# Full attention: the two value halves of a block each one score earlier, and the turn of the maximum rows with them

### What is the reference?

```python
h = _layernorm(x, axis=-1) * (1 + ca) + sa
q, k, v = proj(Wq, bq), proj(Wk, bk), proj(Wv, bv)      # (4, 16, 1024, 8)
scores = jnp.einsum('bhqd,bhkd->bhqk', q, k) * scale
attn = jax.nn.softmax(scores, axis=-1)
ctx = jnp.einsum('bhqk,bhkd->bhqd', attn, v)
x = x + ga * (ctx @ Wo + bo)
# then: x + gb * FFN(h) with two layers of local attention
```

### What was edited?

Before, a block runs score, score, value half 0, score, score, value half 1. After, it runs score, value half 0, score, score, value half 1, score. In the second block of each half of the queries (`late` is false) both value halves stand together, before after the second score and now after the first. `TURN`, the slot of the score banks that the transposed maximum rows take, is `VALUES_AT + 20` and goes from 22 to 21, so the transpose again stands directly in front of value half 0. The order of scores and of first-pass matmuls among themselves is the same, as are the numbers of instructions.

```diff
@@ -454,7 +454,7 @@
     QT = CH // P
     BLOCKS = 2 * KT
     POS = QT * GH
-    VALUES_AT = 2
+    VALUES_AT = 1
     TURN = VALUES_AT + GH * 5
     SLOTS = KT * GH + 1
     LEAD = KT + 4
@@ -866,10 +866,10 @@
                                 weigh(n, 0)
                                 if not late:
                                     weigh(n, 1)
+                            if late and i == GH - 1:
+                                weigh(n, 1)
                             scores(g, j, n, i, final, first and j == 0)
                             next(ahead, None)
-                        if late:
-                            weigh(n, 1)
                         if final and n == FIRST_AT:
                             pe.wait_ge(max_taken, 2 * POS * NG * B)
                             pe.wait_ge(t["context_ready"], 1)
```

### What did one profiled run look like?

How to read it: one execution, slowest core, us unless ns; L and a number is a source line. 1 busy time by engine, 2 the same in 40 slices (tenths; PEclk the granted TensorE clock), 3 DMA queues, 4 the chain that set the end, 5 groups by cost and what they waited for, 6 DMA issues and landing times.

```text
span 1456.7 us, 32501 instructions
## 1 busy us (share of the span) xinstructions
PE 1376.3 (94%) x12926; PEld 603.0 (41%) x12926; DVE 1182.7 (81%) x1426; ACT 1113.2 (76%) x1954; POOL 562.0 (39%) x487
## 2 busy tenths in 40 slices
PE   7799999999999999999779999999999999999986
PEld 4212222222222222222445555555555555555552
DVE  5799999999999999982765777777777778778753
ACT  5449999999999999996546667776667776667753
POOL 4300010221011100111656656666666666665720
PEclk9769999999999999999989999999999999999998
DMA  3924211111121111101111111111111111110102
GB/s 98 316 100 148 46 46 40 54 55 38 38 55 54 38 38 33 33 16 46 45 39 30 30 31 24 38 31 30 31 38 24 38 31 31 33 35 23 31 1 58
DMA packets 52642, 71.57 MB, mean 49 GB/s; under 512 B 12004, under 2 KB 24078, under 8 KB 52366
## 3 DMA queue, kind: packets, MB, share of 16 engines
q1 hardware_dynamic: 52493, 69.50, 17.8%
HBM read 24.52 MB, written 23.33 MB: 33 GB/s over the span
## 4 chain that ended last, share of the span: by engine, by line
PE 80%; ACT 8%; issue 3%; SPq 3%; POOL 2%; DVE 2%; DMA 1%; POOLq 0%; ACTq 0%; DVEq 0%
PE ps_out L835 19%; PE ps_score L819 17%; PE ps_qk L1142 7%; PE ps_turn L1156 4%; PE ps_turn L1194 4%; PE ps_sim L1208 4%; PE ps_b L1239 4%; PE ps_a L1315 3%; PE ps_turn L1133 2%; SPq L81 2%; PE ps_sim L1178 2%; PE ps_turn L1222 2%; ACT probs L722 1%; ACT head_out L684 1%; PE ps_b L1273 1%
## 5 line engine op out<-in xcount | busy, mean ns | idle before, releaser
L750 DVE TENSOR_REDUCE row_max<-ps_max 128x1 f32<-128x1024 f32 x512 | 584.4, 1216 | 8.3 <-PE ps_max L794 7.8
L722 ACT ACTIVATE probs<-ps_score 128x512 f32<-128x512 f32 x1024 | 540.5, 597 | 30.9 <-PE ps_score L819 18.9
L794 PE MATMUL ps_max<-k_stack,q_stack 48*128 48x512 bf16 x1024 | 330.5, 396 | 9.1 <-DMA k_stack<-part_rows 5.0
L819 PE MATMUL ps_score<-q_stack,k_stack 51*128 51x512 bf16 x1024 | 316.8, 385 | 8.4 <-ACT probs L722 6.6
L835 PE MATMUL ps_out<-probs,v_slots 128*16 128x256 f32 x4096 | 314.7, 385 | 0.0
L1777 POOL TENSOR_TENSOR turned<-unit,table 128x1024 f32<-128x1024 f32 x64 | 151.0, 2359 | 265.7 <-DVE unit L1614 265.7
L617 POOL TENSOR_TENSOR max_parts<-zeros,row_max 128x16 bf16<-128x16 f32 x32 | 7.1, 223 | 512.4 <-DVE row_max L750 512.4
L819 PEld LDWEIGHTS ps_score<-q_stack,k_stack 51*128 51x128 bf16 x1024 | 68.3, 93 | 239.0 <-ACT probs L722 216.6
L1781 POOL TENSOR_TENSOR turn_sin<-unit,table 128x512 f32<-128x512 f32 x128 | 160.4, 1276 | 0.0
L1785 POOL TENSOR_TENSOR turned<-turned,turn_sin 128x1024 f32<-128x1024 f32 x64 | 151.2, 2362 | 5.0
L835 PEld LDWEIGHTS ps_out<-probs,v_slots 128*16 128x16 f32 x4096 | 70.8, 94 | 179.3 <-issue 90.2
(11 more groups left out here) (182 smaller groups left out, 2074.2 us busy)
## 6 DMA issues: line engine op xcount, KB each, us to landing
v_mix<-v_aug SPq DMA_DIRECT2D x128, 130.0 KB, 2.3
part_rows<-qk_parts SPq DMA_DIRECT2D x48, 256.0 KB, 5.8
head_rows<-head_out SPq DMA_DIRECT2D x32, 256.0 KB, 3.1
q_stack<-part_rows SPq DMA_DIRECT2D x32, 192.0 KB, 4.6
k_stack<-part_rows SPq DMA_DIRECT2D x32, 192.0 KB, 5.2
x_tok<-in_L_attn_x_dram SPq DMA_DIRECT2D x8, 256.0 KB, 2.8
q_stack<-max_rows SPq DMA_DIRECT2D x128, 3.0 KB
xa<-head_rows SPq DMA_DIRECT2D x4, 512.0 KB, 5.0
```

The lines of the kernel that those rows point to most:

```text
L722: nc.scalar.activation(probs[:, n % RING, h], ps_score[slot % BANKS][:, :], ACT.Exp, scale=ATT_SCALE).then_inc(bank_read, 1)
L750: nc.vector.tensor_reduce(row_max[:, c, h, q:q + 1], ps_max[k % 2][:, :, :].rearrange("p a k -> p (a k)"), AX.X, ALU.max).then_inc(max_tak ...
L794: mm = nc.tensor.matmul(ps_max[k % 2][:, half, :], t["q_stack"][rows, 2 * j + pair, q * P:(q + 1) * P], t["k_stack"][rows, 2 * j + pair, h ...
L819: nc.tensor.matmul(ps_score[slot % BANKS][:, :], t["k_stack"][rows, 2 * j + pair, k * P:(k + 1) * P], t["q_stack"][rows, 2 * j + pair, c * ...
```

### What were the times without the change?

| | before |
|---|---|
| median of 3 runs | 1459.38 us (1458.39 to 1460.66) |
| profiled execution, its own time | 1458.32 us |
| its span in the profile | 1456.7 us |
| TensorE (PE) busy | 1376.3 us, 94% |
| VectorE (DVE) busy | 1182.7 us, 81% |
| ScalarE (ACT) busy | 1113.2 us, 76% |
| GpSimd (POOL) busy | 562.0 us, 39% |
| first-pass matmuls, L794 | 1024, mean 396 ns |
| score matmuls, L819 | 1024, mean 385 ns |
| value matmuls, L835 | 4096 records, mean 385 ns |
| exponentials, L722 | 1024, mean 597 ns |
| maximum reductions, L750 | 512, mean 1216 ns |

### Did it help?

The kernel now needs 6.7% more time.

The kernel after the change takes 1556.59 us (median of 4 runs, 1555.55 to 1557.70) against 1458.89 us before (4 runs, 1457.47 to 1460.66). The ratio is 1.0669, 95% interval [1.0651, 1.0688]: 97.7 us slower. The profiled execution has a span of 1554.7 us.

What follows compares the result with a forecast made beforehand. The prediction took the loop through two ps_max buffers to bound the attention, TensorE waiting in order: 625 + 13 = 638 us against 548 before, about 88 us more. It gave 1546 us, range 1518 to 1570.

Steps and rivals of the forecast that it cites:

- 638 less 548: Attention's 488 first-pass tiles: 625 us plus 13 us after the change, against 548 us before; difference given as about 88 us.
- 1.28 us a tile: Loop through two ps_max buffers: 0.87 + 0.48 + 1.15 + 0.06 = 2.56 us for two tiles, more than 1.12 a tile.
- Where both value halves stand together, 0.43 us more: Blocks with both value halves inside one tile: 1.06 us against 0.63, 30 times, 13 us in all.
- 1.12 us a tile: VectorE's pace in the attention before the change, 89 tiles of maxima in 100 us; 488 tiles gave 548 us.
- The earlier turn as the rival: Transpose follows its last maximum by one score less; GpSimd's parts should still be in time in the slowed stream.
- The opposite way: Real latencies shorter than records, loop fits within 2.24 us, reordered stream keeps pace: about 1459 us; within 0.2% given 3%.

### Why was the prediction right, and where its sum was off?

The forecast was slower, 1546 us in a range of 1518 to 1570; measured were 1556.59 us against 1458.89 before. Direction, cause and range held. The rise was 97.7 us where 88 were given; the forecast's own terms, 638 less 548, make 90.

**The main cause.** A tile of maxima is two matmuls into one of two `ps_max` buffers. The change puts a value half between these two matmuls. The buffer's loop then is: first matmul, value half, second matmul (0.88 us), start of VectorE's reduction (0.45), reduction (1.22), first matmul of the next tile in this buffer (0.06): 2.61 us for two tiles, against 2.19 us of TensorE's own work for them and 2.28 us that they took in the kernel before (18.26 us for 16 tiles). The scores and value halves that the code issues behind the waiting matmul start behind it too, and with them the exponentials: ScalarE's time without work in front of them went from 30.9 to 121.8 us. Two runs show it from both sides. With the values and the turn left at their new places, but the first pass moved by one matmul so that tiles are whole (and the heads reordered, so that a score and its neighbour still use different rows), the kernel took 1462.75 us against 1460.18. With the tiles still split, but each reduction over half of its columns (0.69 us in place of 1.22, with half of the keys left out of the maxima), it took 1462.43 us. The 2 to 3 us that both keep were not traced to a cause.

**"1.28 us a tile" was too small.** The step took 1.15 us for the reduction, near the distance between two reductions back to back (584.4 us for 512, 1.14). That is right for an engine that works without a gap, but a loop pays from the start of a reduction to its end, 1.22 us. With 0.88, 0.45 and 0.06 for the other terms (0.87, 0.48 and 0.06 were used) the tile costs 1.305 us, over 488 tiles 12 us more than summed. The Trainium skill bears on this: Perfetto Trace Analysis, section Optimizing Scalar/DVE Operations, says that the fixed data-access part of such an operation shows in the profiled latency at about twice the time it keeps the engine busy, as the half with the write acknowledgement overlaps with the next instruction. The trace agrees that record and spacing differ: two reductions without a gap are 2.36 us, so the second began 1.14 us after the first, and each record is 1.22 us, 0.08 longer.

**"Where both value halves stand together, 0.43 us more" held.** That turn of the loop measured 3.05 against 2.61 us, 0.44 more. The transpose, also inside a tile, adds 0.17 us (2.78), which the sum had left out: 30 times, 5 us.

**The kernel before was counted at 1.12 us a tile** from 89 reductions in 100 us, some of them only in part inside (548 is 488 at that rate; 488 x 1.12 is 547). Over its attention it is 18.26 / 16 = 1.14 us, with the output copies and transposes in it, so 548 us should have been 557. (VectorE was at its own limit too: 28 reductions without a gap took 31.96 us, 1.14 us apart.) Put right, the terms are 90 + 12 + 5 - 9 = 98 us, against 97.7 measured. That the forecast came within 11 us of the measured time is in part luck, since these 9 us stood against the other errors.

**The earlier turn as the rival.** The forecast held that GpSimd's parts of the maxima would be there in time. In the kernel after they are, 30 times of 31: GpSimd began its last part at 406.43 us and the transpose ran at 407.01. Only the last transpose, where no first pass runs beside it any more, waited 0.8 us. The slowed stream was not needed for it: with the turn alone one score earlier in the old order the kernel took 1459.80 us against 1458.91, no difference.

**The opposite way**, that real latencies would be short enough for the loop to fit under TensorE's work, did not come about: the loop of 2.61 us is 0.42 over TensorE's 2.19 and 0.37 over the 2.24 that were named as the limit. It comes about when the reduction is halved: 2.08 us.

**A loop, not a toll.** With only the second value half of a block moved, 7 of 16 tiles are split, and the kernel took 1530.57 us, 71.7 us more than before, 73% of the full rise. A cost for each moved value half or each split tile would have given 43 to 46 us. One split tile in two already closes the loop of its buffer, and the rest of TensorE's stream waits in line behind it.

### What carries over to other kernels?

Where work is interleaved on an in-order engine, ask of each piece into which producer's unit it falls: a piece between units is free as long as the engine has the time, a piece within a unit holds that unit's buffer longer. Add up the buffer's loop (fill with everything issued in between, hand-over, full latency of the consumer, release) and compare it, divided by the number of buffers, with the engine's own time for a unit. Use the consumer's full record in that sum and not its spacing. And when two streams are interleaved to overlap on different rows of TensorE, moving one by a single step can lose most of what it was to gain: here it took a half of a group from 21.51 us to 21.12 only, and with the heads reordered as well to 18.37.

### What did the runs show of the hardware that was not expected?

- **A score and the first-pass matmul beside it overlap only on different rows.** With score and first-pass matmul on different halves of TensorE's rows both start together and a pair takes 0.22 us. With the first pass moved by one matmul and the old order of heads, half of the pairs shared their rows, the stretch from scores to scores was 1.31 us in place of 1.09, and the kernel took 1559.46 us though no tile was split (12.4 us of it by a low clock, below). With the heads' order changed to fit, 1462.75 us. The Trainium skill, TensorE: Matmul & The Clock Gate, section Part 3: Packing small matmuls — row/col tiling, says that matmuls in different tiles of the array run concurrently, and that they start and end in program order. The traces agree on the first, with four matmuls of two pairs starting at 411.43, 411.43, 411.65 and 411.66 us. On the order of starts the records of the clashing kernel differ: its two scores both start at 408.46 us, and the first-pass matmul that the code issues between them starts at 408.69.
- **TensorE's granted clock rose later when the pairs clashed.** Busy times by stretch of that run:

```profile
90.00:110.00 20.00, 19.69 (x95) 3.84 (x99) 12.47 (x11) 11.44 (x22) 1.10 (x5) 0.50 0.00 0
110.00:140.00 30.00, 29.56 (x195) 6.18 (x187) 19.05 (x17) 17.16 (x34) 1.11 (x5) 0.67 0.01 2
140.00:180.00 40.00, 39.13 (x370) 10.71 (x370) 36.74 (x31) 33.76 (x66) 1.82 (x8) 1.00 0.42 134
```

  The kernel after in the first two of these stretches:

```profile
90.00:110.00 20.00, 19.00 (x133) 4.23 (x135) 14.58 (x13) 13.95 (x27) 1.11 (x5) 0.72 0.01 1
110.00:140.00 30.00, 29.22 (x275) 7.68 (x267) 26.14 (x23) 24.61 (x48) 1.10 (x5) 1.00 0.27 89
```

  The clashing run has 0.50 (1.2 GHz) still from 90 to 110 us and 0.67 on average from 110 to 140, where the kernel after has 0.72 and 1.00. Its half group from 103.77 us on took 33.54 us where the later ones took 21.12, so 12.4 us of its time go with this low clock and not with the clash at full clock. The other kernel with clashing pairs, the one before with its first pass moved, stayed at 0.50 from 90 to 180 us in its profile. TensorE was busy 19.69 of 20 us in the first of these stretches, and 19.00 of 20 in the kernel after, whose clock rose: busy time alone does not tell the two apart.
